# Multi-head attention output path: transposing spread inverse sums instead of the output, and an fp32 output projection

## What was changed

The inverse sums of a tile (128 queries x 8 heads) are made by VectorE at head 1 of the next tile, spread over the 32 columns of each head by GpSimd, turned by two TensorE transposes at head 4 and copied to SBUF by ScalarE. VectorE multiplies them into the output where it lies in PSUM (head 5) and so writes the turned, scaled output in SBUF as fp32; TensorE projects it with the unsplit fp32 weight in two matmuls at head 6. The split of the output weight on GpSimd is gone, as is the copy of the raw output. The projection of a tile falls in the next tile, no longer in the one after it.

```diff
 # slots of the three banks
-            slots += [("raw", g - 1)] * (g > 0 and h == 5) + [("out", g - 2)] * (g > 1 and h == 1) + [("att", g - 1)] * (g > 0 and h == TURN_ATT[g])
-        slots += [("out", T - 2), ("raw", T - 1), ("att", T - 1), ("out", T - 1)]
+            slots += [("wide", g - 1)] * (g > 0 and h == WIDE_AT) + [("out", g - 1)] * (g > 0 and h == OUT_AT)
+        slots += [("wide", T - 1), ("out", T - 1)]
 # GpSimd
+            def spread_inverse(g):
+                pool.wait_ge(inv_done, g + 1)
+                if g >= 1:
+                    pool.wait_ge(wide_full, g)
+                pool.tensor_copy(inv_wide[:], inv[:].unsqueeze(2).to_broadcast([P, H, HD])).then_inc(inv_spread, 1)
...
-            bias.make_bias(pool, 2)
-            pool.tensor_copy(wo_hi[:], wo_raw[:]).then_inc(w_part, 1)
-            pool.wait_ge(w_part, 1)
-            pool.tensor_tensor(wo_lo[:], wo_raw[:], wo_hi[:].bitcast(F32), ALU.subtract).then_inc(w_split, 1)
-            for g in range(3, T):
+            for g in range(2, T):
+                spread_inverse(g - 2)
                 bias.make_bias(pool, g)
             first_norm.constants(pool, consts[1])
+            spread_inverse(T - 2)
+            spread_inverse(T - 1)
 # ScalarE
-            def raw_out(g):
-                act.wait_ge(group_out, g + 1)
-                act.activation(outT[:], ps_o[:, g % 2, :, :], ACT.Copy).then_inc(raw_done, 1)
-            def att_high(g):
-                act.wait_ge(attT_full, g + 1)
-                act.activation(attT_hi[:], bank("att", g)[:, 0:D].rearrange("p (c n) -> p c n", c=DC), ACT.Identity)\
-                   .then_inc(attT_high, 1)
+            def copy_wide(g):
+                act.wait_ge(wide_full, g + 1)
+                if g >= 1:
+                    act.wait_ge(attT_done, g)
+                act.activation(inv_turned[:], bank("wide", g)[:, 0:D].rearrange("p (c n) -> p c n", c=NG), ACT.Copy).then_inc(wide_done, 1)
 # TensorE
-            def turn_raw(g):
...
-            def turn_att(g):
...
+            def spread(g):
+                pe.wait_ge(inv_spread, g + 1)
+                wait_free("wide", g)
+                for c in range(NG):
+                    mm = pe.transpose(bank("wide", g)[:, c * P:(c + 1) * P],
+                                      inv_wide[:, c * GROUP:(c + 1) * GROUP, :].rearrange("p h d -> p (h d)"), ident[:])
+                mm.then_inc(wide_full, 1)
             def project(g):
-                pe.wait_ge(attT_low, g + 1)
+                pe.wait_ge(attT_done, g + 1)
                 wait_free("out", g)
                 for c in range(DC):
-                    mm = three(bank("out", g)[:, 0:D], attT_hi[:, c, :], attT_lo[:, c, :], wo_hi[:, c, :], wo_lo[:, c, :], c, DC - 1)
+                    mm = pe.matmul(bank("out", g)[:, 0:D], attT[:, c, :], wo_in[:, c, :], start=(c == 0), stop=(c == DC - 1))
                 mm.then_inc(wo_full, 1)
 # TensorE, the loop over the steps
-                if g > 0 and h == 5:
-                    turn_raw(g - 1)
-                if g > 1 and h == 1:
-                    project(g - 2)
+                if g > 0 and h == WIDE_AT:      # 4
+                    spread(g - 1)
+                if g > 0 and h == OUT_AT:       # 6
+                    project(g - 1)
                 if n >= GROUP and n % GROUP == GROUP - 1 and n < LAST or n == LAST - 1:
                     weigh(n // GROUP - 1)
-                if g > 0 and h == TURN_ATT[g]:
-                    turn_att(g - 1)
-            project(T - 2)
+            spread(T - 1)
             weigh(STEPS // GROUP - 1)
             pe.wait_ge(taken, STEPS)
             mlp.turn(pe, 0)
-            turn_raw(T - 1)
             pe.wait_ge(preload.loaded, preload.count)
+            pe.wait_ge(attT_done, T)
             fold.fold(pe, 0, 0, mlp.ps_f)
-            turn_att(T - 1)
+            project(T - 1)
             fold.fold(pe, 0, 1, mlp.ps_f)
-            project(T - 1)
 # VectorE
+            def invert(g):
+                dve.wait_ge(exp_done, (g + 1) * H)
+                if g >= 1:
+                    dve.wait_ge(inv_spread, g)
+                dve.reciprocal(inv[:], sums[g % 3][:]).then_inc(inv_done, 1)
             def average(g):
-                dve.wait_ge(exp_done, (g + 1) * H)
-                dve.reciprocal(inv[:, :, 0], sums[g % 3][:]).then_inc(inv_done, 1)
-                dve.wait_ge(inv_done, g + 1)
-                dve.wait_ge(raw_turned, g + 1)
-                dve.tensor_tensor(att[:], bank("raw", g)[:, 0:D].rearrange("p (h d) -> p h d", h=H),
-                                  inv[:].to_broadcast([P, H, HD]), ALU.mult).then_inc(att_done, 1)
-            def att_low(g):
...
+                dve.wait_ge(group_out, g + 1)
+                dve.wait_ge(wide_done, g + 1)
+                if g >= 1:
+                    dve.wait_ge(wo_full, g)
+                dve.tensor_tensor(attT[:], ps_o[:, g % 2, :, :], inv_turned[:], ALU.mult).then_inc(attT_done, 1)
...
-            add_residual(T - 2)
+            invert(T - 1)
             mlp.w1_low_part(dve, 0)
             average(T - 1)
             mlp.split_low(dve, 0, 0)
-            att_low(T - 1)
             mlp.split_low(dve, 0, 1)
             add_residual(T - 1)
```

More of the change, by code:

```diff
@@ L1465, in __init__ @@
         T, NG = N // P, H // GROUP
-        self.wo = sb("wo_raw", [P, DC, D]), sb("wo_hi", [P, DC, D], F32R), sb("wo_lo", [P, DC, D], F32R)
+        self.wo = sb("wo", [P, DC, D])
         self.bo_row = sb("bo_row", [P, D])
@@ L1472, in __init__ @@
         self.probT = [sb(f"probT{m}", [P, GROUP, T, P]) for m in range(2)]
-        self.outT = sb("outT", [P, NG, P])
-        self.inv, self.att = sb("inv", [P, H, 1]), sb("att", [P, H, HD])
-        self.attT = sb("attT_hi", [P, DC, P], F32R), sb("attT_lo", [P, DC, P], F32R)
+        self.inv, self.inv_wide, self.inv_turned = sb("inv", [P, H]), sb("inv_wide", [P, H, HD]), sb("inv_turned", [P, NG, P])
+        self.attT = sb("attT", [P, DC, P])
 class Started:
@@ L1492, in heads_and_mlp @@
     LAST = STEPS - 1
+    WIDE_AT, OUT_AT = 4, 6
     with ExitStack() as ctx:
@@ L1498, in heads_and_mlp @@
         ident = consts[0]
-        (wo_raw, wo_hi, wo_lo), bo_row, score, row_min, prob = buffers.wo, buffers.bo_row, buffers.score, buffers.row_min, buffers.prob
-        sums, probT, outT, inv, att, (attT_hi, attT_lo) = buffers.sums, buffers.probT, buffers.outT, buffers.inv, buffers.att, buffers.attT
+        wo_in, bo_row, score, row_min, prob = buffers.wo, buffers.bo_row, buffers.score, buffers.row_min, buffers.prob
+        sums, probT, attT = buffers.sums, buffers.probT, buffers.attT
+        inv, inv_wide, inv_turned = buffers.inv, buffers.inv_wide, buffers.inv_turned
         with ExitStack() as banks:
@@ L1510, in heads_and_mlp @@
         mlp = FeedForward(nc, ctx, "mlp", consts, x_new, x_res, preload, fold, w_dir_parts, first_norm, adj, N)
-        TURN_ATT = [H - 1] * (T - 1) + [H - 2]
         slots = []
@@ L1522, in bank @@
             return ps_t[slot_at[use] % len(ps_t)]
[L1524 to L1527, removed]
+        names = ("w_in score_full taken exp_done turned evac_a evac_d "
+                 "group_out inv_done inv_spread wide_full wide_done attT_done wo_full x_done res_ready")
+        (w_in, score_full, taken, exp_done, turned, evac_a, evac_d,
+         group_out, inv_done, inv_spread, wide_full, wide_done, attT_done, wo_full, x_done, res_ready) = (sem(n) for n in names.split())
         def sync(sp):
@@ L1532, in sync @@
             sp.wait_ge(score_full, 1)
-            sp.dma_start(wo_raw[:], wo.rearrange("(c p) n -> p c n", p=P)).then_inc(w_in, 16)
+            sp.dma_start(wo_in[:], wo.rearrange("(c p) n -> p c n", p=P)).then_inc(w_in, 16)
             sp.dma_start(bo_row[:], bo.partition_broadcast(P)).then_inc(w_in, 16)
@@ L1598, in scalar @@
                     exps(n + 1)
[L1599 to L1604, removed]
                 evacuate(n)
+                if g > 0 and h == WIDE_AT:
+                    copy_wide(g - 1)
                 if h in (1, 2) and g < T - 1:
@@ L1611, in scalar @@
                 mlp.w1_high_part(act, k)
-            raw_out(T - 1)
+            copy_wide(T - 1)
             mlp.split_high(act, 0)
-            att_high(T - 1)
             mlp.scalar(act)
         def tensor(pe):
[L1618 to L1622, removed]
             def scores(n):
@@ L1647, in wait_free @@
                     pe.wait_ge((evac_a, evac_d)[last[2]], last[1] + 1)
[L1648 to L1651, removed]
+                elif last[0] == "wide":
+                    pe.wait_ge(wide_done, last[1] + 1)
                 else:
@@ L1667, in weigh @@
                 g, hg = divmod(m, NG)
-                if hg == 0 and g >= 1:
-                    pe.wait_ge(raw_done, g)
+                if hg == 0 and g >= 2:
+                    pe.wait_ge(attT_done, g - 1)
                 pe.wait_ge(evac_a, GROUP * (m + 1))
@@ L1716, in tensor @@
                 turn(n)
```

(40 more changed lines are left out.)

## What the kernel has to compute

```python
q = (nx @ wq + bq).reshape(b, s, H, HD).transpose(0, 2, 1, 3)      # H = 8, HD = 32
k = (nx @ wk + bk).reshape(b, s, H, HD).transpose(0, 2, 1, 3)
v = (nx @ wv + bv).reshape(b, s, H, HD).transpose(0, 2, 1, 3)
bias = jnp.where(adj_matrix > 0, 0.1 * edge_attr_matrix * adjf, -jnp.inf)[:, None]
scores = jnp.einsum('bhqd,bhkd->bhqk', q, k) / np.sqrt(HD) + bias
attn = jax.nn.softmax(scores, axis=-1)
out = jnp.einsum('bhqk,bhkd->bhqd', attn, v).transpose(0, 2, 1, 3).reshape(b, s, d)
x1 = residual + (out @ wo + bo)
n2 = _ln(x1, ln2_g, ln2_b)
mlp = jax.nn.gelu(n2 @ w1 + b1, approximate=False) @ w2 + b2
return x1 + mlp
```

## Where the time went without the edit

| | us |
|---|---|
| median of three runs | 460.82 (459.48 to 461.08) |
| the profiled execution | 459.57 |
| its span (slowest core, 6) | 457.8 |

### Its profile

How to read it: one execution, slowest core, us unless ns; L and a number is a source line. 1 busy time by engine, 2 the same in 40 slices (tenths; PEclk the granted TensorE clock), 3 DMA queues, 4 the chain that set the end, 5 groups by cost and what they waited for, 6 DMA issues and landing times.

```text
span 457.8 us, 9657 instructions; the slowest of 8 cores (455.3 to 457.8 us)
## 1 busy us (share of the span) xinstructions
PE 433.1 (95%) x3792; PEld 383.7 (84%) x3792; DVE 353.0 (77%) x721; ACT 278.6 (61%) x480; POOL 112.4 (25%) x193
## 2 busy tenths in 40 slices
PE   8788899999999989999999999999999999999995
PEld 7676678878878878698988998889998899988995
DVE  5767899899899996866675878557766778857776
ACT  3327999899899788643537565434454645546552
POOL 2120630220220110230000576304450045400443
PEclk9999999999999999999999999999999999999999
DMA  6699601101108501251124220500000000000001
GB/s 170 172 216 196 146 0 49 47 2 48 47 3 242 141 3 34 93 185 53 40 57 162 93 93 5 134 2 1 0 1 0 2 1 1 0 1 2 24 24 46
DMA packets 18829, 29.08 MB, mean 64 GB/s; under 512 B 3544, under 2 KB 13152, under 8 KB 18784
## 3 DMA queue, kind: packets, MB, share of 16 engines
q1 hardware_dynamic: 18768, 28.46, 22.8%
q10 hardware_dynamic: 16, 0.00, 0.0%
HBM read 21.11 MB, written 1.05 MB: 48 GB/s over the span
## 4 chain that ended last, share of the span: by engine, by line
PE 68%; DVE 14%; ACT 9%; issue 4%; DMA 3%; POOL 2%; SPq 0%; DVEq 0%; ACTq 0%
PE heads_ps_t L1662 7%; PE heads_ps_o L1676 6%; PE att_ps_t L500 5%; PE att_ps_o L404 4%; PE att_ps_o L405 4%; PE att_ps_o L406 4%; PE att_ps_s L404 4%; PE att_ps_s L405 4%; PE att_ps_s L406 4%; PE heads_ps_s L1636 4%; DVE heads_score L1750 3%; ACT heads_prob L1573 3%; DMA q_stack<-mask 1%; DVE dir_y L985 1%; DMA proj_w_raw<-L_gnn_wk 1%
## 5 line engine op out<-in xcount | busy, mean ns | idle before, releaser
L1750 DVE CUSTOM_DVE_ANT_0 heads_score<-heads_ps_s,bias_bias 128x1024 f32<-128x1024 f32 x64 | 77.7, 1216 | 10.4 <-PE heads_ps_s L1636 10.4
L1573 ACT ACTIVATE heads_prob<-heads_score,heads_row_min 128x1024 f32<-128x1024 f32 x64 | 73.5, 1149 | 20.1 <-DVE heads_row_min L1750 18.7
L1662 PEld LDWEIGHTS heads_ps_t<-ident,heads_prob 128*128 128x128 f32 x512 | 57.9, 140 | 23.0 <-ACT heads_prob L1573 10.7
L1662 PE MATMUL heads_ps_t<-ident,heads_prob 128*128 128x128 f32 x512 | 68.3, 275 | 7.5 <-DVE heads_attT_lo L1770 2.5
L346 ACT ACTIVATE att_prob_hi<-att_ps_t 128x512 fp32r<-128x512 f32 x48 | 26.2, 596 | 49.8 <-PE att_ps_t L500 49.8
L1636 PE MATMUL heads_ps_s<-k_stack,q_stack 96*128 96x512 f32 x128 | 45.0, 433 | 3.1 <-DMA q_stack<-mask 1.6
L1081 POOL TENSOR_TENSOR bias_bias<-bias_bias,bias_edges 128x1024 f32<-128x1024 f32 x8 | 19.2, 2397 | 111.2 <-DVE bias_bias L1067 111.2
L1756 DVE COPY heads_probT<-heads_ps_t 128x512 f32<-128x512 f32 x64 | 43.8, 685 | 0.3 <-PE heads_ps_t L1662 0.2
L404 PE MATMUL att_ps_o<-v_hi,att_prob_hi 128*128 128x256 f32 x144 | 41.6, 289 | 0.0
L405 PE MATMUL att_ps_o<-v_lo,att_prob_hi 128*128 128x256 f32 x144 | 40.1, 279 | 0.0
L406 PE MATMUL att_ps_o<-v_hi,att_prob_lo 128*128 128x256 f32 x144 | 40.0, 278 | 0.0
(11 more groups left out here) (335 smaller groups left out, 1153.0 us busy)
## 6 DMA issues: line engine op xcount, KB each, us to landing
bias_bias<-adj SPq DMA_DIRECT2D x8, 512.0 KB, 3.4
mask<-adj SPq DMA_DIRECT2D x4, 1024.0 KB, 5.4
dir_adj_sb<-adj_turned SPq DMA_DIRECT2D x8, 512.0 KB, 3.5
k_stack<-mask SPq DMA_DIRECT2D x12, 256.0 KB, 5.8
q_stack<-mask SPq DMA_DIRECT2D x6, 384.0 KB, 7.2
mask<-L_gnn_w SPq DMA_DIRECT2D x2, 1024.0 KB, 9.5
x_a<-x SPq DMA_DIRECT2D x4, 256.0 KB, 4.6
out<-x_a SPq DMA_DIRECT2D x8, 128.0 KB, 1.7
```

The costliest lines, as they stand in the source:

```text
L1573: act.activation(prob[n % 2][:], score[n % 3][:], ACT.Exp, bias=row_min[n % 3][:], scale=-1.0, accum_out=sums[g % 3][:, h:h + 1]).then_inc ...
L1662: mm = pe.transpose(bank("turn", n, k)[:, c * P:(c + 1) * P], prob[n % 2][:, at:at + P], ident[:])
L1750: dve.tensor_tensor_reduce(score[n % 3][:], ps_s[n % 2][:], bias.bias[g % 2][:], 1.0, 3.0e38, ALU.add, ALU.min, row_min[n % 3][:]).then_in ...
```

## Timing with the edit

New time over old: 1.005, so close to no change.

| | before | after |
|---|---|---|
| median of 7 runs each, us | 460.42 (459.35 to 461.08) | 462.55 (462.0 to 463.51) |
| ratio | | 1.005, 95% interval 1.0035 to 1.0066 |
| span of the profiled execution, us | 457.8 | 461.7 |

The change made the kernel slower by 2.1 us, about 0.5%. The forecast was 455.3 us, with a range of 451.5 to 459.5 us. In some executions of the experiments, of the kernel before too, two or more cores show a granted clock of 0.82 to 0.94 and the time is 2 to 11% longer; the ratios and distances given here leave such executions out, and those of the kernel with the empty slot are from its six cores at 0.992 or more.

What follows compares the result with a forecast made beforehand. TensorE was taken to set the heads stage's pace. Savings of 0.37 + 0.35 + 0.27 = 1.0 us per tile over tiles 1 to 5, less 0.27, plus about 0.4 each for tiles 6 and 7, sum 5.5: 455.3 us, range 451.5 to 459.5.

Steps and rivals of the forecast that it cites:

- The bound: Heads stage: TensorE sets the pace, with loops through VectorE and ScalarE at the tile boundary.
- Second transposes and low half off the path: Tile boundary: removing two transposes of the scaled output saves 0.37 us, removing the low half of its split 0.35 us.
- The projection, 0.27 us less: Each tile's projection: two fp32 matmuls at 0.22 us, 0.43 us in all, replace six fp32r ones taking 0.70 us.
- The move of the projection: Projection moved from head 1 to head 6: the forecast sum had no term for it.
- The count over the tiles: Tiles 1 to 5 give 5.0 us, less 0.27 for tile 1; tiles 6 and 7 about 0.4 us each.
- The end of the stage, even: Way into the MLP: 0.6 us charged for waiting on reciprocal and spread, 0.7 us back from split and second transposes.
- The strongest way to the other side: Saved TensorE time becomes waits for VectorE, and the end's serial spread costs 1.5 us more: 461.5 us; slower given 0.04.
- the two outcomes that had been given 0.13 and 0.04: Whole kernel: time within 0.5% of before, chance 0.13; slower, chance 0.04.

## Review

### Why the prediction was wrong

**Main cause.** The kernel went from 460.42 to 462.55 us because the projection of a tile was moved from head 1 two tiles later to head 6 of the next tile, right before step 7 (one step is one head of one tile) and the product with V. With the projection and its residual put back at head 1, and the rest of the change kept, a tile took 16.46 us instead of 17.45, and the kernel 0.9952 of the time before. From the first exponential to the first MLP matmul the move cost 6.0 us (148.84 against 142.82), and the rest of the change gave 4.1 us back (from 146.90).

At head 6 two things delay the product with V side by side:

- **The work.** The projection waits for VectorE's product that makes attT, and then its four matmuls run ahead of the scores and transposes of step 7. In the changed kernel this stands on the chain of waits, 1.13 us for the projection. Nothing stood against it at the old place: from one product with V to the next, heads 0 to 3 took 8.43 us with the projection at head 1 and 8.42 us without it, because there TensorE otherwise waited for ScalarE.
- **The bank.** The projection's output claims one of the three rotating PSUM banks behind the transposes of step 6. Three banks and two halves per step mean that a step's halves normally go into the banks of the second half two steps back and of the first half one step back. A claim in between moves them to both halves of the step just before, so that TensorE waits for VectorE's newest eviction, which here stands behind the product that makes attT and behind bias and minimum of a later step. With the projection at head 1 and only an empty place added to the bank order behind step 6, and no instruction, a tile took 17.37 us, 0.91 us more than without it.

The two overlap. From the start of step 6's transposes to the product with V it takes 2.52 us with neither, 3.45 us with the empty place, and 3.51 us in the changed kernel, whose chain shows the projection and no wait for an eviction. With half of the projection's matmuls left out the bank took over, and a tile still took 17.38 us. That the bank alone is enough is shown by a run; that the work alone is enough is read from the chain, and no run shows it.

It is not the number of claims: the kernel before has three in a tile (behind heads 1, 5 and 7), the changed kernel two (behind heads 4 and 6), and the fast kernel with the projection at head 1 also two (behind heads 1 and 4).

The prediction, step by step:

- **The bound.** It held that TensorE sets the pace, with loops through VectorE and ScalarE. That holds: with the projection at head 1 the chain over a whole tile is TensorE alone.
- **Second transposes and low half off the path, 0.37 + 0.35 us.** Right in kind and near in size. The kernel before with the fp32 projection and no low half, but still two turns of the output, ran at 16.81 us per tile, 0.32 us less than before, although the projection grew. The full change with the projection at head 1 ran another 0.35 us lower. That part holds all that turning the inverse sums brings, one claim on a bank fewer among it, and was not taken apart. One detail was read wrongly: the prediction had the next transposes wait for an eviction that the low half delays. They waited 0.40 us for the low half itself, the last reader of the bank that they write. So a wait for a bank was already in the trace before.
- **The projection, 0.27 us less.** Wrong in sign. It took 0.22 us for an fp32 product of 128x256, from four instructions of another matmul line that took 1.03 us together. But 0.22 us is one instruction, and each such product is two of them: two products are four instructions and 4 x 0.217 = 0.87 us (0.90 us on the chain), 0.17 us more than the six fp32r ones. The same count could be read before: 512 products of probabilities and V were 1024 matmuls in the page of the profile. The Trainium skill says on "FP8 and Floating Point Precision", under "TensorE Precision Notes", that true FP32 takes four passes through the array; the trace is near it, with 0.43 us for an fp32 product against 0.117 us for an fp32r one, 3.7 times.
- **The move of the projection, charged with nothing.** This is the step that turned the sign. The sum had only durations, and no term for the place of the projection: neither for work in a stretch where TensorE has no slack, nor for the order of the banks. The move cost 0.99 us in each tile. The Trainium skill advises, on "Perfetto Trace Analysis" under "Matmuls", that independent matmul groups rotate through different PSUM banks so that evictions overlap the next matmuls. They do rotate here; one empty slot at this place in the rotation cost 0.91 us per tile.
- **The count over the tiles.** Tile 1 was given all savings but 0.27 us. In the kernel before it had no projection and no low half, and in the changed kernel it has a projection, so by the prediction's own prices it gives 0.37 - 0.43 us, about nothing. What was put at 0.4 us in tile 6 was 0.67 us with the projection at head 1 (17.79 to 17.12 us), and in the last tile's heads there was no gain (15.20 to 15.31 us).
- **The end of the stage, even.** Near. The spread took 0.40 us instead of 0.6; the wait ahead of the last product with V was charged at 0.6 us and cost 0.86 us on that product's start; the way out gave 0.30 us net. With the last two transposes of the inverse sums issued behind that product, the MLP started only 0.18 us sooner.
- **The strongest way to the other side** was named as waits for VectorE plus a costlier spread at the end, for 461.5 us; 460.8 us and its 1.5 us make 462.3, and the difference has no working. That the measured time is near either figure is luck: TensorE does wait for VectorE, but ahead of the moved projection or through its bank, in the tiles and not at the end. The measured ratio of 1.005 lies at the edge of the two outcomes that had been given 0.13 and 0.04.

Had the projection kept its place, the change would have been a gain: 0.9952 of the time before (0.9937 to 0.9967). The fp32 projection alone, in the old path, gave 0.9948 (0.9924 to 0.9972), the same within the intervals.

Open: from the first MLP matmul to the end, the changed kernel takes 0.7 us more than before (275.1 against 274.4 us), and the variants 0.3 to 0.8 us more; this was not traced to a cause. In the last tile's heads the move cost 0.82 us (16.13 against 15.31), near what it cost elsewhere; why the rest of the change gave nothing back there (15.31 against 15.20 us before), while the fp32 projection alone gave 0.33 us (14.87 us), was not taken apart.

### What to carry to other kernels

When a diff moves a user of shared, rotating buffers, write down for each later use which earlier use it now waits for, before any durations are summed: a slot is a dependence even when it holds no work. And when a trial takes half of the work out and nothing moves, look at the new chain before calling the work harmless: here halving the moved matmuls changed 0.07 us and an empty slot 0.91 us, because two delays of nearly the same size lay side by side. To learn what the place costs, put the whole thing back. Last, count instructions, not calls: fp32 products of matrices appear twice in this profile.

### What was not expected of the hardware

An fp32 product of 128x128 by 128x256 ran as two matmul instructions with starts 0.22 us apart, each with its own weight load. The spread of 128x8 values to 128x256 on GpSimd took 0.40 us, less than the 0.6 us that a quarter of its 128x1024 addition had suggested.
